# Second layer of a graph network: k plus the edge term written beside the gather ring, and the ring slot released behind the four additions

**Trace summary.** One profiled execution on the slowest core, in us unless ns is written; L12 is line 12 of the kernel. 1 busy time (PEld: TensorE's weight loads), 2 busy tenths in 40 slices (PEclk: granted clock), 3 DMA queues, 4 the chain that ended last, 5 costly groups with the idle time before them and its releaser, 6 DMA issues.

```text
span 2050.8 us, 45437 instructions
## 1 busy us (share of the span) xinstructions
PE 1758.8 (86%) x12948; PEld 1565.3 (76%) x12949; DVE 1703.1 (83%) x3880; ACT 1132.6 (55%) x2527; POOL 874.1 (43%) x914
## 2 busy tenths in 40 slices
PE   0476999999999999898887888888888888888877
PEld 0366999999999999646776777777777777777765
DVE  7968999999999999424898888888888888888885
ACT  2332665665566566535665555655655565555533
POOL 2342000000000000035777777777777777777740
PEclk6677999999999999866899898888888888888888
DMA  2223111111111111044444444444444444444441
GB/s 81 59 48 29 36 38 37 38 38 36 38 38 36 38 38 36 28 139 132 123 120 118 116 118 117 116 117 118 117 117 117 118 118 118 116 116 117 115 130 37
DMA packets 163816, 172.43 MB, mean 84 GB/s; under 512 B 39150, under 2 KB 133224, under 8 KB 163718
## 3 DMA queue, kind: packets, MB, share of 16 engines
q0 software_dynamic: 42592, 114.12, 19.7%
q1 hardware_dynamic: 117092, 55.48, 10.9%
q10 hardware_dynamic: 4034, 1.84, 0.3%
HBM read 148.60 MB, written 23.52 MB: 84 GB/s over the span
## 4 chain that ended last, share of the span: by engine, by line
POOL 35%; PE 34%; issue 14%; ACT 8%; DVE 7%; DMA 2%; POOLq 0%; ACTq 0%; SPq 0%; DVEq 0%
POOL arena L747 34%; PE acc L1556 13%; PE acc L1536 10%; ACT arena L1275 5%; PE acc L1634 2%; PE aside L1564 2%; DMA attic<-in_edge_attr 1%; ACT arena L1264 1%; PE acc L1546 1%; PE acc L1683 1%; PE acc L1772 1%; PE acc L1757 1%; PE acc L1831 1%; DVE attic L839 1%; PE acc L1633 1%
## 5 line engine op out<-in xcount | busy, mean ns | idle before, releaser
L747 POOL DMA_INDIRECT arena<-kv_d,arena x832 | 813.0, 977 | 985.0 <-DMA kv_d<-arena 721.1
L1556 PE MATMUL acc<-arena 128*128 128x100 f32 x3200 | 396.7, 279 | 35.8 <-DVE arena L907 25.1
L1556 PEld LDWEIGHTS acc<-arena 128*128 128x128 f32 x3200 | 384.0, 197 | 37.5 <-issue 35.6
L907 DVE TENSOR_SCALAR arena<-iotas,arena 128x100 f32<-128x100 f32 x1600 | 409.5, 333 | 0.0
L1264 ACT ACTIVATE arena<-acc 128x400 f32<-128x400 f32 x400 | 179.7, 501 | 314.8 <-PE acc L1556 313.6
L1536 PE MATMUL acc<-hs,arena 128*128 128x128 f32 x2500 | 320.0, 280 | 0.0
L1683 PE MATMUL acc<-tables,arena 128*128 x1664 | 286.3, 327 | 34.5 <-DVE xs L1134 33.6
L1772 PE MATMUL acc<-we_s,attic 32*128 32x128 f32 x1664 | 239.5, 290 | 73.0 <-DVE arena L1126 72.0
L1536 PEld LDWEIGHTS acc<-hs,arena 128*128 128x128 f32 x2500 | 301.4, 196 | 0.0
L901 DVE TENSOR_TENSOR arena<-iotas,tables 128x1024 f32<-128x1024 f32 x200 | 244.7, 1223 | 53.3 <-PE acc L1556 37.6
L1683 PEld LDWEIGHTS acc<-tables,arena 128*128 128x128 f32 x1664 | 249.7, 230 | 50.5 <-issue 42.1
(11 more groups left out here) (283 smaller groups left out, 1621.1 us busy)
## 6 DMA issues: line engine op xcount, KB each, us to landing
arena<-kv_d,arena POOLq DMA_INDIRECT x832
attic<-attr_d SPq DMA_DIRECT2D x832, 16.0 KB
attic<-in_edge_attr SPq DMA_DIRECT2D x100, 128.0 KB, 2.2
attr_d<-arena SPq DMA_DIRECT2D x100, 128.0 KB
hs<-joint_d SPq DMA_DIRECT2D x260, 0.1 KB
kv_d<-arena SPq DMA_DIRECT2D x6, 512.0 KB, 2.9
x_d<-xs SPq DMA_DIRECT2D x1, 1792.0 KB, 6.8
skip_d<-hs ACTq DMA_DIRECT2D x1, 1792.0 KB, 7.2
```

The source lines that it names most:

```text
L747: pool.indirect_dma_start(out=kv_src[:, k, m, :, :].rearrange("p t f -> p (t f)"), out_offset=None, in_=kv_d, in_offset=bass.IndirectOffse ...
L907: ins = V_.tensor_scalar(key_hot[:, r, m, :], iotas[:, 1:KEYS + 1], key_ring[:, k, v:v + 1], wgt_ring[:, k, v:v + 1], ALU.is_equal, ALU.mult)
L1556: ins = T_.matmul(bank(2 * r + m // HALF)[:, m % HALF * KEYS:(m % HALF + 1) * KEYS], low_hot[:, r, m, :], key_hot[:, r, m, :], start=True, ...
```

**Old kernel.**

| what | value |
|---|---|
| time, median of 3 runs | 2057.66 us (2057.39 to 2063.56) |
| the profiled execution | 2052.68 us, its span 2050.8 us |
| TensorE busy | 1758.8 us (86%) |
| VectorE busy | 1703.1 us (83%) |
| ScalarE busy | 1132.6 us (55%) |
| GpSimd busy | 874.1 us (43%) |
| chain that ended last, by engine | GpSimd 35%, TensorE 34%, issue 14%, ScalarE 8%, VectorE 7%, DMA 2% |

**Task.**

```python
q = (x @ Wq + bq).reshape(n, H, C)            # n = 3125, H = 4, C = 32
k = (x @ Wk + bk).reshape(n, H, C)
v = (x @ Wv + bv).reshape(n, H, C)
e = (edge_attr @ We).reshape(-1, H, C)        # 103125 edges
kj = k[src] + e
vj = v[src] + e
alpha = jnp.einsum('ehc,ehc->eh', q[dst], kj) / np.sqrt(C)
amax = jax.ops.segment_max(alpha, dst, num_segments=n)
ex = jnp.exp(alpha - amax[dst])
denom = jax.ops.segment_sum(ex, dst, num_segments=n)
alpha = ex / (denom[dst] + 1e-16)
agg = jax.ops.segment_sum(vj * alpha[:, :, None], dst, num_segments=n)
```

**Modification.** The sum of k and the edge term no longer goes back into the ring slot but into two buffers of their own (`keyed`), one for each half, which the product then reads. The write of the next row numbers moves from behind the second product to right behind the four additions. It is an addition of float zeros (`naught`) to a float table, with an int32 result, in place of an int32 copy; ahead of it stands a wait for the last addition.

```diff
-        src_e = sb("src_e", [P, VC * P + 4 * G], i32)
+        src_e = sb("src_e", [P, VC * P + 4 * G])
+        naught = sb("naught", [P, G])
...
+        key_1 = over(xs, HALF * F)
...
+        keyed = [a.rearrange("p (s f) -> p s f", s=HALF) for a in (over(hs, HALF * F), key_1)]
...
-            V_.memset(src_e[:, VC * P:], 0)
+            V_.memset(src_e[:, VC * P:], 0.0)
+            V_.memset(naught[:, :], 0.0)
...
                 for j in range(2):
                     dve.wait_ge(s_edge[j], 2 + g + 1)
                     edge = bank(1 + j).rearrange("p (s f) -> p s f", s=HALF)
-                    V_.tensor_tensor(kv_src[:, k, parts[j], 0, :], kv_src[:, k, parts[j], 0, :], edge, ALU.add)
+                    V_.tensor_tensor(keyed[j], kv_src[:, k, parts[j], 0, :], edge, ALU.add)
                     V_.tensor_tensor(v_ring[:, s, parts[j], :, 0:C], kv_src[:, k, parts[j], 1, :].rearrange("p s (h c) -> p s h c", h=H),
                                      edge.rearrange("p s (h c) -> p s h c", h=H), ALU.add).then_inc(s_kve[j], 1)
+                dve.wait_ge(s_kve[1], 1 + g + 1)
+                V_.tensor_tensor(src_ring1[:, k, :], src_e[:, bass.ds(G * g + 4 * G, G)], naught[:, :], ALU.add).then_inc(s_src1[k], 1)
                 if soft is not None:
                     reach_of(soft, i, s)
 
                 def half(j):
                     dve.wait_ge(s_kve[j], 1 + g + 1)
                     dve.wait_ge(s_q[j], g + 1)
-                    V_.tensor_tensor(prod[:, j, :].rearrange("p (s f) -> p s f", s=HALF), kv_src[:, k, parts[j], 0, :],
+                    V_.tensor_tensor(prod[:, j, :].rearrange("p (s f) -> p s f", s=HALF), keyed[j],
                                      bank(3).rearrange("p (s f) -> p s f", s=HALF), ALU.mult).then_inc(s_prod[j], 1)
-                    if j:
-                        V_.tensor_copy(src_ring1[:, k, :], src_e[:, bass.ds(G * g + 4 * G, G)]).then_inc(s_src1[k], 1)
```

**Effect.** The edit cost 0.86% of the run time.

| | before | after |
|---|---|---|
| time, median of 5 runs each | 2057.39 us (2046.43 to 2063.56) | 2074.39 us (2072.04 to 2075.47) |
| ratio of the runs | | 1.0086, 95% interval 1.0057 to 1.0114 |
| span of the profiled execution | 2050.8 us | 2070.5 us |
| granted TensorE clock, mean | 0.869 | 0.872 |

The change makes the kernel slower by 0.86%, about 17 us.

What follows compares the result with a forecast made beforehand. The prediction took GpSimd's serial gathers, about 1060 us, to bound the second layer. Early release, 5.5 us, plus replacing the copy, 17.5 us, made 23 us saved: 2035 us, range 2022 to 2049.

Steps and rivals of the forecast that it cites:

- GpSimd's stream sets the pace: Second layer: GpSimd issues 832 gathers one after the other, about 1060 us; only what shortens its own stream counts.
- the early release brings about 5.5 us: GpSimd's waits for a ring slot: first reuse resumes about 4.0 us sooner, the other five waits, 1.5 us, go.
- the 4.0 us forecast: First reuse of a ring slot: released behind the additions, GpSimd resumes about 4.0 us sooner.
- The five other waits, 1.5 us: GpSimd's ring-slot waits besides the one at the first reuse: claimed to go, 1.5 us.
- the copy of the row numbers held the gathers, 17.5 us to be gained: VectorE's int32 copy beside gathers: given about four fifths of the gathers' 22 us excess, 17.5 us.
- The total to be gained from held gathers, 22 us: Second layer's gathers: whole excess over an undisturbed gather of 0.95 us, 27 ns x 832 = 22 us.
- float additions don't hold gathers: VectorE float additions beside gathers show no lengthening in the same stretch; the added float addition is given none of the excess.
- the slack of 133.6 us, in which VectorE waited for gathers, covers the added wait: VectorE: wait ahead of the addition costs perhaps 0.2 us a slot, covered by its 133.6 us of waiting for gathers.
- The way to the other side that I named: Addition holds gathers; VectorE's round, 0.2 us longer, sets pace in 39 of 104 slots: 8 us more, 2066 us; slower 0.04.

**Why the prediction was wrong.**

The forecast was 2035 us (2022 to 2049), 1.1% faster; the kernel took 2074.39 us, 0.86% slower.

**The main cause of the measured outcome.** GpSimd's gathers, issued one behind the other 1.25 us apart, set the pace of the second layer. A gather that starts while VectorE multiplies the messages (values from the ring times softmax weights), an instruction of 1.25 us with both inputs in SBUF, is held until 0.82 us behind its end. The added write of the row numbers and its wait stand ahead of the first product and put that multiplication 0.35 us later in VectorE's round. The round begins when the gathers land, so the multiplication moves against the gathers too, and the one that starts under it is held longer: the mean gather went from 977 to 1005 ns, 22.9 us in all, of which the gathers under the multiplication account for 22.6 us (25.1 us of extra time before, 47.7 us after), against 4.0 us gained at the first reuse of a ring slot. With the early write alone put back behind the second product the kernel took 2057.6 us (0.9999 of before); with the slot released late but an idle write and its wait kept at the early place it took 2076.2 us (1.0118). With the multiplication's second operand read from PSUM, in a kernel that leaves the softmax weights out of the messages, no gather was held under it, the mean was 949 ns and the time 2030.03 us (0.9883).

**That GpSimd's stream sets the pace: right.** From the first gather to the last the stream grew by 18.8 us and the span by 19.7 us.

**That the early release brings about 5.5 us: right in its main part.** The wait at the first reuse fell from 10.99 to 7.04 us, the 4.0 us forecast. The five other waits, 1.5 us, brought nothing; each was 0.3 us, the gap that stands ahead of every gather.

**That the copy of the row numbers held the gathers, 17.5 us to be gained: this step failed.** With a float addition in the copy's place and nothing else ahead of the products, the mean gather stayed at 980 ns and the kernel took 2057.6 us (0.9999): of the 17.5 us nothing was there to be gained. I saw a gather of 1.28 us (1408.05 to 1409.33) end together with the copy and took the copy for the cause. The cause was the multiplication that I had not looked at, from 1407.27 to 1408.52, in the timeline of the kernel before:

```profile
1407.27 1.25 DVE L1109 TENSOR_TENSOR attic<-arena,hs 128x1056 f32<-128x1056 f32 x1
```

The gather ended 0.81 us behind it. The copy was the one that waited: of the 98 copies that began during a gather, 94 took 0.30 to 0.39 us and ended with that gather; the other four took 0.16 or 0.17 us, two of them in the gather's last 0.15 us and two early in it. The total to be gained from held gathers, 22 us, was read rightly, but none of it was the copy's.

**That float additions don't hold gathers: right for those I looked at, wrong as a rule.** They read one operand from PSUM. When an addition of 128x384 with a PSUM operand was added to each round of the changed kernel, the gathers under it took 0.95 us and the kernel 2059.25 us; with both its operands in SBUF it held them to 0.82 us behind its end, and the kernel took 2086.02 us. The write that the change adds has both inputs in SBUF too, but is short (0.17 us), and only one gather of the whole trace started under it.

**That the slack of 133.6 us, in which VectorE waited for gathers, covers the added wait: right for VectorE's own pace, and the second step that failed.** The prediction put the cost of the added wait and write at nothing, and had no term for the place of the instructions behind them; it was the 22.9 us of longer gathers. VectorE did absorb them (its waiting for gathers fell to 120.1 us), and so did it absorb the addition of 0.46 us a round. But an instruction's delay moved a later instruction against the other engine. It isn't monotonic: with that further 0.46 us the kernel took 2059.25 us instead of 2074.39 us, because in 50 of the 104 rounds no gather was then held under the multiplication, against 28. And with no work added or taken away, only the first reduction put behind the multiplication, it took 2053.91 us (0.9998). The delay was 0.35 us where I had put 0.2 us.

The way to the other side that I named, the small addition holding the gathers and VectorE's rounds setting the pace in 39 slots, is not what happened: the small write took 0.17 us throughout, and 76 of the 88 long gathers end 0.82 us behind the multiplication.

The Trainium skill, page "SBUF — State Buffer", section "Who interferes with whom", says that a VectorE instruction with two SBUF inputs contends with a GpSimd instruction that reads SBUF. The traces agree: 75 held gathers under the multiplication before, and none once it had one SBUF input.

The Trainium skill's same page, section "SBUF: two separate sides", also says that whichever of the two starts first gets the shared ports for the whole instruction and the other fully blocks. The traces agree that either can hold the other. In the kernel before, 18 gathers started within 0.035 us of the multiplication's start; they took their usual 0.95 us, and all but one of the multiplications took 1.28 to 1.32 us instead of 1.25 us. With the PSUM operand 13 gathers started so, and each multiplication took 1.25 us. The traces don't show that a gather blocks for its whole length: a multiplication that began 0.59 us into a gather took its usual 1.25 us, and so did that gather its 0.95 us. The gather needs the shared way for a short stretch only, and by the 0.82 us that it takes once it is let go, that stretch lies some 0.13 us behind its start; that it reads its row numbers from SBUF then would fit, but was only argued.

**What to carry to other kernels.**

When an engine off the critical path shares something with the one on it, ask of every instruction put ahead of a long one not what it costs in time but where it moves the long one to. List, over the whole trace, the instructions that are longer than usual and look for the constant distance to the end of another; two that merely end together may both be waiting for a third. A VectorE instruction with two SBUF inputs beside a stream of indirect DMAs from GpSimd is worth trying with one operand in PSUM, or at a place where no gather starts. What it costs to bring the softmax weights to PSUM was not measured: the kernel of 2030.03 us leaves them out.

**What the runs showed that I had not expected.**

- A gather of GpSimd that starts under a VectorE instruction with two SBUF inputs ends 0.82 us behind that instruction's end, for sizes of 128x1056 and 128x384 alike; one that starts under an instruction with one SBUF and one PSUM input takes 0.95 us.
- A gather already 0.13 us or more under way is not held, and doesn't hold the VectorE instruction. One that starts within some 0.03 us of that instruction's start is not held either, but holds it by up to 0.07 us.
- The int32 copy of eight columns waited for the gather in flight in 94 of 98 cases (0.30 to 0.39 us instead of 0.17; two that began early in a gather did not), while a float addition with an int32 result in its place takes 0.16 to 0.17 us beside gathers. It was worth nothing here (2057.6 us, 0.9999).
- Adding 0.46 us of work to each of 104 rounds of an engine made the changed kernel 0.8% faster (1.0086 to 1.0007 of the kernel before).
